# A second output-weight buffer, x loaded in the opening, a reordered first slot and three-operand VectorE forms in an attention and mixture-of-experts block

**Trace summary.** One profiled execution on the slowest core, in us unless ns is written; L12 is line 12 of the kernel. 1 busy time (PEld: TensorE's weight loads), 2 busy tenths in 40 slices (PEclk: granted clock), 3 DMA queues, 4 the chain that ended last, 5 costly groups with the idle time before them and its releaser, 6 DMA issues.

```text
span 851.6 us, 35095 instructions
## 1 busy us (share of the span) xinstructions
PE 764.2 (90%) x14631; PEld 660.0 (78%) x14631; DVE 558.8 (66%) x1869; ACT 483.3 (57%) x941; POOL 488.7 (57%) x621
## 2 busy tenths in 40 slices
PE   6888699999999999999899997778999989899894
PEld 4566577777777778777777876678999989899893
DVE  5556377877877778867877776523766655566662
ACT  4546366676667667667666764324555454455441
POOL 2111326766667667657576674572666665765754
PEclk9999899999999999999999999879999999999997
DMA  5469911232232131222121121115667667567553
GB/s 198 164 200 324 308 62 53 78 118 75 90 126 92 66 127 68 100 93 85 43 81 49 54 77 41 40 26 171 129 137 166 122 137 161 114 146 160 100 86 41
DMA packets 66860, 96.03 MB, mean 113 GB/s; under 512 B 7682, under 2 KB 48642, under 8 KB 66584
## 3 DMA queue, kind: packets, MB, share of 16 engines
q1 hardware_dynamic: 34136, 50.26, 18.8%
q0 software_dynamic: 21760, 31.66, 16.6%
q10 hardware_dynamic: 10816, 11.96, 4.6%
HBM read 38.97 MB, written 63.36 MB: 120 GB/s over the span
## 4 chain that ended last, share of the span: by engine, by line
PE 49%; POOL 16%; issue 12%; DMA 9%; DVE 9%; ACT 3%; POOLq 1%; ACTq 0%; DVEq 0%; SPq 0%
PE SB L1456 6%; DMA out<-EX,desti 5%; PE SCW L1399 5%; PE PM L1487 5%; PE SCW L1715 4%; POOL out L626 4%; POOL idle L456 4%; PE PJ L1487 3%; PE SCW L1384 3%; PE SCW L1353 3%; PE PM L1444 3%; PE PJ L1497 2%; PE PM L1432 2%; POOL slot_rows L510 2%; DMA slot_rows<-Hrow,sloti 2%
## 5 line engine op out<-in xcount | busy, mean ns | idle before, releaser
L510 POOL DMA_INDIRECT slot_rows<-Hrow,sloti x128 | 137.3, 1073 | 94.9 <-PE SCW L1399 52.7
L626 POOL DMA_INDIRECT out<-EX,desti x80 | 126.0, 1575 | 23.2 <-POOL idle L456 10.5
L456 POOL TENSOR_TENSOR idle<-mhalf 128x1 f32<-128x1 f32 x136 | 63.2, 465 | 81.7 <-DVE EX L1283 50.4
L984 DVE TENSOR_TENSOR Sm<-SCW,tri 128x512 f32<-128x512 f32 x128 | 82.1, 682 | 31.2 <-PE SCW L1353 26.5
L1456 PE MATMUL SB<-w_og,AK 128*128 128x256 f32 x256 | 72.4, 405 | 8.1 <-POOL w_og L593 6.3
L560 POOL TENSOR_TENSOR hT<-Sm,hT 128x512 fp32r<-128x512 f32 x30 | 38.3, 1278 | 70.2 <-ACT hT L680 69.4
L845 ACT ACTIVATE OTs<-SCW 128x512 f32<-128x512 f32 x64 | 38.3, 598 | 70.8 <-PE SCW L1399 70.8
L884 ACT ACTIVATE VA<-SCW 128x512 f32<-128x512 f32 x80 | 47.9, 599 | 41.0 <-PE SCW L1715 40.5
L695 ACT ACTIVATE N<-X,nb,rs 128x256 f32<-128x256 f32 x128 | 66.2, 589 | 6.8 <-POOL nb L570 4.8
L1399 PE MATMUL SCW<-Sm,VA 64*17 64x64 f32 x4096 | 59.1, 222 | 11.8 <-issue 11.7
L1144 DVE TENSOR_TENSOR X<-X,SB 128x256 f32<-128x256 f32 x64 | 26.8, 419 | 59.3 <-PE SB L1456 57.2
(11 more groups left out here) (253 smaller groups left out, 1957.1 us busy)
## 6 DMA issues: line engine op xcount, KB each, us to landing
Hrow<-slot_rows SPq DMA_DIRECT2D x32, 516.0 KB, 4.3
slot_rows<-erow ACTq DMA_DIRECT2D x1, 10400.0 KB, 43.3
X<-x SPq DMA_DIRECT2D x16, 512.0 KB, 5.0
out<-X SPq DMA_DIRECT2D x16, 512.0 KB, 2.9
QT<-slot_rows SPq DMA_DIRECT2D x8, 516.0 KB, 3.7
Hrow<-MB SPq DMA_DIRECT2D x8, 512.0 KB, 3.5
MB<-mod_rows SPq DMA_DIRECT2D x1, 2048.0 KB
slot_rows<-Hrow,sloti POOLq DMA_INDIRECT x128
```

The lines of the kernel that those rows point to most:

```text
L456: pool.tensor_tensor(idle[:, k:k + 1], mhalf[:, 0:1], mhalf[:, 0:1], ALU.add).then_inc(breath, 1)
L510: pool.indirect_dma_start(xe, bass.IndirectOffsetOnAxis(sloti[:, par, k, t:t + 1], 0), Hrow[:, par, t, :], None, bounds_check=last_slot, o ...
L626: pool.indirect_dma_start(out, bass.IndirectOffsetOnAxis(desti[s % 2][:, a:a + 1], 0), Ys[s % 2][:, a, :], None, bounds_check=TOK - 1, oob ...
L984: dve.tensor_tensor(Smh(T % 2)[:, 2 * b:2 * b + 2], SCW[:, 2 * b:2 * b + 2, 0:2 * P].rearrange("p r (m i) -> p r m i", i=CH), tri64[:].uns ...
```

**Starting point.**

| what | before |
|---|---|
| time, median of 3 runs | 850.97 us (846.32 to 857.72) |
| profiled execution, own time | 853.34 us |
| its span | 851.6 us |
| granted TensorE clock, mean | 0.972 |
| TensorE busy | 764.2 us, 90% of the span |
| VectorE / ScalarE / GpSimd busy | 558.8 / 483.3 / 488.7 us |
| TensorE busy in 20 to 40 / 40 to 60 us | 15.93 / 16.58 us of 20 |
| TensorE busy in 60 to 80 / 80 to 110 us | 18.27 of 20 / 21.36 of 30 us |
| mean busy share of the DMA engines, 20 to 40 / 40 to 60 / 60 to 80 / 80 to 110 us | 0.35 / 0.72 / 0.93 / 0.98 |
| TensorE busy in 150 to 550 us | 371.75 us of 400 |
| longest TensorE wait for the first `w_og` | 3.4 us |

**Reference program.**

```python
mod = (silu(c) @ wmod)                      # sa, ca, ga, sb, cb, gb, each 256 wide, one set per sequence
h = layernorm(x) * (1 + ca) + sa
q, k, v = phi(h @ wq), phi(h @ wk), h @ wv  # 16 heads of 16, phi = elu + 1
S_t = S_{t-1} + k_t v_t ; z_t = z_{t-1} + k_t            # causal linear attention
x = x + ga * ((S_t q_t / max(z_t . q_t, 1e-6)) @ w_out.T)
h = layernorm(x) * (1 + cb) + sb
x = x + gb * moe(h)     # 8 experts, top 2 by the router's logits, capacity 1280 slots for each expert
```

**Change tried.**

- `w_og` gets a second buffer in a part of `Sm` that nothing else uses after the opening. Sequences take the two in turn, and GpSimd writes the next one two slots before the sequence begins (the first in slot 0).
- Groups 2 to 7 of x are loaded ahead of the wait for the modulation rows; the other eight are loaded one by one behind the stores of finished groups, in place of a loop that loaded all of them at once.
- In the slot q = 0 the logits go to the bank `MD` instead of `PJ[0]`, so the first transposes of stage 1 on TensorE stand together ahead of the output product, and ScalarE reads the first of them ahead of the logits. The wait for the low part of `hT` is split by column half.
- Small VectorE operations with one or two operands become `scalar_tensor_tensor` with an operand of ones (or a multiplication by 1.0) more.

```diff
+EARLY = 8
+        w_ogs = [w_og[:], Smf[:, H * CH:H * CH + DC * D].rearrange("p (c n) -> p c n", c=DC)]
 def lgt_of(g):
-            return PJ[1 if g == GROUPS - 2 else 0][:, 0:P]
+            return (PJ[1] if g == GROUPS - 2 else MD)[:, 0:P]
 # sync
+            def load_rows_of(g):
+                sp.wait_ge(x_in[g % 2], g // 2 * 16)
+                sp.dma_start(X[:, g * GT:(g + 1) * GT, :], xg[g]).then_inc(x_in[g % 2], 16)
+
+            for g in range(2, EARLY):
+                load_rows_of(g)
             sp.wait_ge(gate_fix, 5)
             sp.dma_start(mod_rows, mod12.rearrange("p k d -> p (k d)")).then_inc(mb_in, 16)
-            for k in range(2):
-                sp.wait_ge(x_in[k], 16)
-                sp.dma_start(X[:, (2 + k) * GT:(3 + k) * GT, :], xg[2 + k]).then_inc(x_in[k], 16)
             sp.wait_ge(mb_in, 16)
             sp.dma_start(MB[:].rearrange("p b k d -> p b (k d)"),
                          mod_rows.unsqueeze(0).to_broadcast([P, BATCH, 4 * D])).then_inc(mb_in, 16)
-            with sp.Fori(2, GROUPS // 2) as i:
-                for k in range(2):
-                    sp.wait_ge(x_in[k], i * 16)
-                    sp.dma_start(X[:, bass.ds(i * (2 * GT) + k * GT, GT), :],
-                                 x[bass.ds((i * 2 + k) * GW, GW), :].rearrange("(t p) d -> p t d", p=P)
-                                 ).then_inc(x_in[k], 16)
             for g in range(GROUPS):
                 leave(g)
+                if group_ok(g + EARLY):
+                    load_rows_of(g + EARLY)
 # gpsimd, slot n
-                if tile_ok(n - 1) and n % TPB == 1:
-                    if n == 1:
+                if n == 0 or (tile_ok(n) and n % TPB == TPB - 2 and n // TPB + 1 < BATCH):
+                    b = (n + 2) // TPB
+                    if n == 0:
                         pool.wait_ge(w_in, 48)
                         pool.wait_ge(mb_in, 32)
-                    at_least(pool, op_full, T - 1)
-                    pool.tensor_tensor(w_og[:], w_o[:], MB[:, n // TPB:n // TPB + 1, 0, :]
+                        pool.wait_ge(mod_mm, 3)
+                    at_least(pool, op_full, (b - 1) * TPB)
+                    pool.tensor_tensor(w_ogs[b % 2], w_o[:], MB[:, b:b + 1, 0, :]
 # scalar, slot n
+                if stage1 and q == 0:
+                    stage1_transposed(G, 0)
                 if routed and step == "columns":
                     logits_kept(g)
                 if stage1 and q == 0:
-                    for cidx in range(DC):
-                        stage1_transposed(G, cidx)
-                        stage1_hi(G, cidx)
+                    stage1_hi(G, 0)
+                    stage1_transposed(G, 1)
+                    stage1_hi(G, 1)
 # vector
+            one_each = e12[:, 0, :].unsqueeze(2)
-                dve.tensor_scalar(nm[:].unsqueeze(2), mv[:, :, 0:1], -1.0, None, ALU.mult)
-                dve.tensor_scalar(vp[:].unsqueeze(2), mv[:, :, 1:2], LN_EPS, None, ALU.add).then_inc(s_vp, 1)
+                dve.scalar_tensor_tensor(nm[:].unsqueeze(2), mv[:, :, 0:1], -1.0, one_each, ALU.mult, ALU.mult)
+                dve.scalar_tensor_tensor(vp[:].unsqueeze(2), mv[:, :, 1:2], LN_EPS, one_each, ALU.add, ALU.mult
+                                         ).then_inc(s_vp, 1)
-                    done(dve.tensor_scalar(lp[:], lp[:], -104.0, None, ALU.max))
+                    done(dve.scalar_tensor_tensor(lp[:], lp[:], -104.0, wide(e12[:, 0, :]), ALU.max, ALU.mult))
-                    done(dve.tensor_tensor(pbase[:], pbase[:], drop[:], ALU.add))
+                    done(dve.scalar_tensor_tensor(pbase[:], pbase[:], 1.0, drop[:], ALU.mult, ALU.add))
-                    done(dve.tensor_tensor(gk[:], e12[:], esum[:].unsqueeze(1).to_broadcast([P, 2, GT]), ALU.mult))
+                    done(dve.scalar_tensor_tensor(gk[:], e12[:], 1.0, esum[:].unsqueeze(1).to_broadcast([P, 2, GT]),
+                                                  ALU.mult, ALU.mult))
-                    done(dve.tensor_copy(sloti[:, pg], slot[:]))
+                    done(dve.scalar_tensor_tensor(sloti[:, pg], slot[:], 1.0, e12[:, 0:1, :].to_broadcast([P, 2, GT]),
+                                                  ALU.mult, ALU.mult))
-                    done(dve.tensor_scalar(esum[:], esum[:], 1e-6, None, ALU.add))
+                    done(dve.scalar_tensor_tensor(esum[:], esum[:], 1e-6, e12[:, 0, :], ALU.add, ALU.mult))
 # tensor
 def head_rows(T):
                 pe.wait_ge(state_read, min(T + 2, TILES))
+                g, step = routing(T)
+                if group_ok(g) and step == "columns":
+                    pe.wait_ge(lgt_done, g + 1)
 def out_product(T):
-                    last = mm(SB[:, 0:D], ATs[:, cc, :], w_og[:, cc, :], start=(cc == 0), stop=(cc == DC - 1))
+                    last = mm(SB[:, 0:D], ATs[:, cc, :], w_ogs[T // TPB % 2][:, cc, :], start=(cc == 0), stop=(cc == DC - 1))
 def stage1_transposes(G, gn, cidx):
-                elif group_ok(gn - 2):
-                    pe.wait_ge(lgt_done, G - 2 + 1)
 def stage1_qk(G, m):
-                    if m == 0 and hp == 1:
-                        pe.wait_ge(h_lo, 2 * N + 2)
                     for cc in range(DC):
+                        if m == 0 and hp == 1:
+                            pe.wait_ge(h_lo, 2 * N + cc + 1)
 def logits(g):
-                if g == GROUPS - 2:
-                    pe.wait_ge(state_read, TILES)
+                pe.wait_ge(state_read, TILES if g == GROUPS - 2 else 4 * g + 10)
 # slot n, q = 0
                     stage1_transposes(G, gn, 0)
+                    stage1_transposes(G, gn, 1)
                 if tile_ok(n - 1):
                     out_product(n - 1)
-                if stage1 and q == 0:
-                    stage1_transposes(G, gn, 1)
```

**Effect.** New time over old: 1.0113, so slower.

The changed kernel takes 858.9 us (median of 10 runs, 852.91 to 861.44), the kernel before 849.05 us beside it (10 runs, 844.75 to 857.72). The ratio is 1.0113, with a 95% interval of 1.0078 to 1.0147. Medians are over all runs of a kernel; ratios are over those runs of it that were not disturbed, so where a kernel's runs scatter widely the two can differ (in the last experiment only six of twelve runs count for the ratio).

The account below looks back on a forecast made before the run. TensorE was taken to bound the kernel up to about 550 us. Gains of 3 + 3 + 3 + 3 + 0, about 12 us, gave 839 us, between 828 and 851 in eight cases of ten.

Parts of the forecast that it names:

- spreading the loads gives TensorE 3 us: From 60 to 110 us: twelve pressed loads of x become four before it and eight spread out, winning TensorE 3 us.
- Opening: Opening chain: loading x before the modulation-row broadcast shortens it by 3 to 4 us, of which TensorE gets about 3.
- Second weight buffer: Steady part: a second buffer takes away TensorE's wait at each new sequence, 2.9 us in all.
- VectorE forms: Steady part: three-operand forms at 199 ns save some 25 us of VectorE work, of which 3 us count.
- Reordered slot: Steady part, first slot: the new order removes no wait of weight, 0 to 1 us gained.
- The other side: Opening: six early loads delay the modulation rows 5 us or more, stops only move, new kept-logits wait: 856 us.

Follow-up runs that it names:

- the last experiment: Kernel before with only TensorE's part of the reordered first slot, ScalarE in its old order: median 854.08 us over 12 runs, ratio 1.0000.

**Why the prediction was wrong.**

The prediction forecast 839 us (828 to 851), 12 us faster; measured were 858.9 us against 849.05. The main cause of the outcome is the eight loads of x that were moved out of the stretch from 37 to 68 us, where all were issued one behind the other, to places behind the stores between 68 and 306 us. With these eight loads kept together and all else as changed the kernel took 848.54 us, 1.0019 of the kernel before (0.9982 to 1.0056) in place of 1.0113 (1.0078 to 1.0147). The second cause is the reordered first slot: with it alone put back to the old order the kernel took 853.59 us, ratio 1.0041. Even without both the forecast gain of 12 us is not there: 847.86 us, ratio 0.9980.

**The step that failed was that spreading the loads gives TensorE 3 us.** The prediction saw that TensorE loses 10.4 of 50 us from 60 to 110 us, while the DMA engines are 93 to 98% busy, took it that twelve loads of x fill them, and gave the loads no price at their new places. Both were wrong. What fills the DMA engines of the kernel before from 60 to 110 us is, by queue and by issue (KB each, us to landing):

```profile
q10 hardware_dynamic: 10256, 10.65, 70.7%
q1 hardware_dynamic: 3696, 3.67, 23.9%
...
slot_rows<-erow ACTq DMA_DIRECT2D x1, 10400.0 KB, 43.3
X<-x SPq DMA_DIRECT2D x4, 512.0 KB, 6.0
```

Most of it is one transfer of 10.65 MB, the first filling of the experts' slots, which ScalarE issues and the change leaves as it is; eight of the twelve loads had been issued before 60 us. One stop there did shrink, from 4.42 to 2.55 us, but the gain did not last.

The price at the new places came between tiles 5 and 9. In the changed kernel a store, a broadcast and a load of x filled the DMA engines until 115.4 us, a packet of the instruction queue started only then, and TensorE stood for 3.05 us. In the two other kernels with spread loads it stood there for 2.20 and 2.09 us, with the last eight loads together for 1.49 and 1.29 us. Between VectorE's additions of the output product of tile 5 and tile 9 the three kernels with spread loads lost 2.7 to 4.7 us on the kernel before, and the two with the loads together won 1.4 to 1.7 us. The changed kernel also stopped for 2.19 us up to 278.8 and for 2.52 us up to 313.0 us, each time some 7 us after a load of x was issued (at 271.36 and 305.88 us), and each stop was followed by 3.4 us at a granted clock of 0.5; the kernel before has no stop over 1.5 us from 110 to 530 us, and its clock stayed at 1.00 there. But these later stops cannot be put on the loads: the two other kernels with the same loads stood for 1.44 us at most from 270 to 320 us, and two kernels that move no load behind 70 us stood for 2.26 us (up to 308.2) and for 2.54 us (up to 304.1), at half clock behind it. That an instruction packet waits for data is inferred from the times at 115.4 us; that the place of the eight loads costs 5 to 8 us is shown by the runs.

The Trainium skill, "Runtime: NRT & Kernel Launch", section "Instruction fetch mechanics", says that each sequencer fetches its program by a DMA queue of its own in blocks of 16 KiB and that the cost of crossing a block is "mostly hidden". The trace agrees on the block (113 packets, 1.85 MB, so 16.4 KB each). It agrees on the rest by number, as the changed kernel has 85 packets from 100 to 545 us and only 17 stops of over 0.4 us without a cause, and less by weight: these stops add up to some 21.5 us.

**Opening: right in mechanism, but given back.** The forecast was that the broadcast of the modulation rows gets 3 to 4 us shorter and TensorE wins about 3. The broadcast took 6.50 us in place of 11.25, the first output weights started at 41.85 us in place of 44.64, and VectorE's addition of the output product came 3.1 us earlier for the first tile and 5.1 us earlier for tile 5. By tile 9 the lead was 0.5 us, while with the last eight loads kept together it was 6.7 us.

**Second weight buffer: right in mechanism, its worth in time not measured by itself.** The forecast was 2.9 us in the steady part. TensorE's waits for these weights fell from 6.3 us in four stops to 1.0 us in one, in the whole kernel.

**VectorE forms: the saving was mis-sized, and did not reach TensorE.** The forecast was some 25 us less VectorE work, 3 of which TensorE would get, by taking 199 ns, the mean of one operation with three operands, for all. The negated mean went from 15.2 to 11.5 us in 28, the cut-off of the logits from 6.3 to 2.9, the variance from 6.5 to 4.3, the base from 6.1 to 5.4; the gate product stayed at 7.4, and the slot number and the sum rose by 0.4 each. That is 9.2 us by these groups from 60 to 590 us, and VectorE's busy time over the whole kernel did not fall (560.2 us, 558.8 before). The mean of a group hid that single operations take 0.1 to 0.2 us or much longer, by what GpSimd does beside them. Beside an indirect DMA of GpSimd the negated mean took 0.41 us before and takes 0.16 us after. Before:

```profile
155.58 1.21 POOL L510 DMA_INDIRECT slot_rows<-Hrow,sloti  x1 [0.30 <-issue]
...
156.37 0.41 DVE L1039 TENSOR_SCALAR nm<-mv 128x4 f32<-128x4 f32 x1
```

After, and further down the gate product in its new form:

```profile
155.03 1.22 POOL L512 DMA_INDIRECT slot_rows<-Hrow,sloti  x1 [0.30 <-issue]
...
155.82 0.16 DVE L1047 SCALAR_TENSOR_TENSOR nm<-mv,e 128x4 f32<-128x4 f32 x1
...
165.04 1.43 POOL L498 TENSOR_TENSOR Hrow<-N,MB 128x256 f32<-128x256 f32 x2
...
165.78 0.71 DVE L1130 SCALAR_TENSOR_TENSOR gk<-e,esum 128x8 f32<-128x8 f32 x1
```

Beside an arithmetic operation of GpSimd the three-operand form of the gate product takes 0.71 us, where the old one took 0.70: it ends with GpSimd's operation. The Trainium skill, "SBUF — State Buffer", section "SBUF: two separate sides", says that VectorE and GpSimd share one pair of ports as an exclusive lock, and that a VectorE operation with two inputs from SBUF is locked out only by a GpSimd operation that reads SBUF. By that rule the gate product with its two inputs waits in either form, and the trace agrees, with 464 and 465 ns on average. And TensorE's largest wait for VectorE, for the attention's normalised output, did not fall: it rose from 5.7 to 8.3 us.

**Reordered slot: forecast 0 to 1 us of gain, measured a loss of 3 to 6 us.** In a stretch without stops the forecast holds: the four tiles 53 to 57 take 30.0 us in the old and in the new order. The loss was seen both ways, with the reordered slot alone in the kernel before (1.0108, four runs) and by putting it back (1.0041 in place of 1.0113). Why it costs stays open. With TensorE's part of it alone the median was 854.08 us but the ratio 1.0000, so the run did not tell TensorE's order from ScalarE's. The reordered slot also makes the program 14 instructions longer, and TensorE's stops come at other instructions (after 5842 matmuls in place of 5845); with 14 waits added that are met at once the kernel before took 1.0006 of its time, but its program did not get longer, so this rival was not tested.

**The other side as the prediction put it** was 856 us with stops that only move and a new wait for the kept logits. Its figure is near the measured one, but by another way. The stops grew: without a visible cause TensorE stood for 19.6 to 21.7 us from 100 to 545 us in the three kernels with spread loads, and for 13.4 to 18.8 us in the seven others. A wait for the kept logits is not among TensorE's waits, and the early loads did not delay the modulation rows (their broadcast began at 33.42 us, 33.26 before).

What is left when both costs are taken out, the early loads, the buffer and the VectorE forms together, is a ratio of 0.9980 (0.9937 to 1.0024): 1.7 us, and at most some 5, where the prediction had 9 us for them. In that kernel's trace a lead of 6.1 us at tile 9 is gone at tile 63; 3.2 us of it go between tiles 29 and 33, with the stop of 2.54 us. Where the rest of the forecast gain is lost was not settled.

**What to carry to other kernels.**

Moving a bulk load is not free where it arrives: eight loads of 512 KB kept together in the opening (34 to 56 us) were 5 to 8 us cheaper here than the same loads one by one behind the stores. Give each moved transfer a price at its new place, and ask of a busy stretch which transfer fills it before taking it that fewer loads will empty it. An experiment that is to make a program longer has to be checked by its instruction count. Read a gain in the opening at several later landmarks, since a lead of 5 us at tile 5 was gone at tile 9. Before an operation is recast because its mean is long, look at single ones of it beside what the neighbouring engine does: the negated means got shorter beside an indirect DMA of GpSimd, and not beside its arithmetic.

**What the runs showed of the hardware that was not expected.**

- TensorE's stops without a visible cause come at fixed places of the program, about 125 recorded matmuls or a multiple of it apart, and each of the 148 over 0.4 us ended 2.2 to 3.4 us after a packet of 16 KB of the instruction queue had started.
- A stop of TensorE can cost more than itself: behind the stop of 3.05 us the granted clock went to 0.50 within 1.2 us and stayed there for 3.4 us (118.9 to 122.3 us: 25 matmuls; the next 3.4 us at 1.00: 127, though not of the same shapes). Behind a stop of 2.00 us in the kernel before it stayed at 1.00.
- A VectorE operation on 128x4 or 128x8 elements takes 0.10 to 0.17 us at its shortest and up to 0.73 us beside an arithmetic operation of GpSimd, with three operands or with fewer; beside an indirect DMA of GpSimd the negated mean took 0.41 us in its form with one input and 0.16 us in that with two.
- Fourteen waits more in the source, on a semaphore that had long been reached, added no instruction to the program (35095 in both) and no time (1.0006, 0.9971 to 1.0040).
